# A low-rank product's moving operand packed from 260 columns to 228

**Profiler page.** One profiled execution on the slowest core, in us unless ns is written; L12 is line 12 of the kernel. 1 busy time (PEld: TensorE's weight loads), 2 busy tenths in 40 slices (PEclk: granted clock), 3 DMA queues, 4 the chain that ended last, 5 costly groups with the idle time before them and its releaser, 6 DMA issues.

```text
span 2270.0 us, 49193 instructions
## 1 busy us (share of the span) xinstructions
PE 2197.9 (97%) x15855; PEld 1662.0 (73%) x15855; DVE 1988.9 (88%) x4440; ACT 1364.6 (60%) x2719; POOL 1089.4 (48%) x888
## 2 busy tenths in 40 slices
PE   5499999999999999999999999999999999999997
PEld 3377777777777777777777777777777777777775
DVE  5788988988988988898898898898898889889885
ACT  1466666665665665665666666666565566566653
POOL 4544544545444544544554454544554454455442
PEclk9699999999999999999999999999999999999998
DMA  4233233233233223323323323323322332332330
GB/s 127 42 43 36 37 46 44 27 45 46 26 44 46 27 43 46 28 42 46 33 37 46 40 31 45 46 25 44 46 26 43 46 27 42 46 29 41 46 19 10
DMA packets 51186, 91.52 MB, mean 40 GB/s; under 512 B 15252, under 2 KB 15348, under 8 KB 51160
## 3 DMA queue, kind: packets, MB, share of 16 engines
q1 hardware_dynamic: 46112, 89.60, 31.5%
q10 hardware_dynamic: 5048, 1.59, 0.3%
HBM read 57.22 MB, written 16.78 MB: 33 GB/s over the span
## 4 chain that ended last, share of the span: by engine, by line
PE 95%; DVE 3%; issue 0%; ACTq 0%; POOL 0%; ACT 0%; DMA 0%; POOLq 0%; DVEq 0%
PE pair_r L752 11%; PE pair_r L754 10%; PE pair_r L753 10%; PE pair_a L767 6%; PE pair_a L904 5%; PE pair_o L746 4%; PE pair_o L962 3%; PE pair_r L790 3%; PE pair_r L746 3%; PE pair_o L775 3%; PE pair_o L782 3%; PE pair_o L963 3%; PE pair_o L966 3%; PE pair_a L798 3%; PE pair_o L805 2%; PE pair_o L897 2%
## 5 line engine op out<-in xcount | busy, mean ns | idle before, releaser
L467 POOL TENSOR_TENSOR gate_lo<-gate_l,gate_hi 128x512 fp32r<-128x512 f32 x128 | 163.9, 1303 | 301.7 <-ACT gate_hi L615 301.7
L453 POOL TENSOR_TENSOR rs_a<-var_a,minus_half 128x2 f32<-128x2 f32 x64 | 45.0, 704 | 385.1 <-DVE var_a L1129 385.1
L573 ACT CAST xhat_hi<-pair_o 128x512 fp32r<-128x512 f32 x64 | 37.4, 585 | 234.4 <-PE pair_o L746 234.4
L657 ACT ACTIVATE v_e<-pair_r,onehot_rs 128x512 f32<-128x512 f32 x256 | 155.0, 689 | 14.5 <-PE pair_a L904 13.3
L499 POOL TENSOR_TENSOR state<-state,dec_first 128x1280 f32<-128x1280 f32 x64 | 149.4, 2335 | 14.0 <-DVE dec_first L1314 9.8
L475 POOL TENSOR_TENSOR kt<-k,e1m 128x512 f32<-128x512 f32 x64 | 83.8, 1310 | 136.2 <-ACT e1m L635 136.2
L597 ACT ACTIVATE gate_l<-gate_l 128x1024 f32<-128x1024 f32 x64 | 67.9, 1061 | 110.2 <-DVE gate_l L1163 110.2
L485 POOL TENSOR_TENSOR o_rs<-o_var,minus_half 128x8 f32<-128x8 f32 x64 | 128.7, 2010 | 6.9
L483 POOL TENSOR_TENSOR o<-o,g_silu 128x512 f32<-128x512 f32 x64 | 81.9, 1279 | 100.8 <-ACT q L649 100.8
L904 PE MATMUL pair_a<-v_e,kt 128*64 128x256 f32 x1024 | 125.4, 387 | 3.5 <-DVE o L1231 3.5
L904 PEld LDWEIGHTS pair_a<-v_e,kt 128*64 128x64 f32 x1024 | 68.0, 137 | 79.0 <-issue 47.6
(11 more groups left out here) (382 smaller groups left out, 7766.4 us busy)
## 6 DMA issues: line engine op xcount, KB each, us to landing
ctx<-in_ctx SPq DMA_DIRECT2D x64, 512.0 KB, 3.6
xs<-in_x SPq DMA_DIRECT2D x64, 256.0 KB, 3.7
depool_last<-depool SPq DMA_DIRECT2D x64, 256.0 KB, 11.2
out<-x_late SPq DMA_DIRECT2D x64, 256.0 KB, 2.2
k<-e1m SPq DMA_DIRECT2D x128, 2.0 KB, 1.7
ctx<-in_L_xattn_W_in SPq DMA_DIRECT2D x1, 1024.0 KB, 6.3
k<-gate_l SPq DMA_DIRECT2D x64, 2.0 KB, 1.7
q<-in_L_ffn_Wq SPq DMA_DIRECT2D x2, 256.0 KB, 7.6
```

Of the source, the lines that this page charges most:

```text
L467: g.tensor_tensor(gate_lo[:, z, :], gate_l[:, z, :], gate_hi[:, z, :].bitcast(F32), ALU.subtract).then_inc(s[lo], 1)
L657: last = sc.mul(v_e[:, e, :], bank[3][:, :], onehot_rs[:, e:e + 1])
```

**Starting point.**

| what | before |
| --- | --- |
| time, median of 3 | 2268.08 us (2267.24 to 2268.49) |
| profiled execution: its time / its span | 2271.72 us / 2270.0 us |
| PE (matmul) busy | 2197.9 us, 97% of the span |
| PEld (weight load) busy | 1662.0 us, 73% |
| DVE busy | 1988.9 us, 88% |
| ACT / POOL busy | 1364.6 us, 60% / 1089.4 us, 48% |
| granted TensorE clock | 0.986 of full speed |
| low-rank matmuls, 128x260 moving | 3 groups of 256: 72.5, 73.0 and 72.6 us busy, mean 283, 285 and 284 ns |

**Task.**

```python
LORA, GATE_LR, N_EXP = 64, 16, 4
q2 = x @ Wqa @ Wqb            # Wqa (512, 64)
k2 = softmax(x @ Wka @ Wkb)   # Wka (512, 64)
g = x @ Wga @ Wgb             # Wga (512, 64)
gk1 = log_sigmoid(x @ Wg1a @ Wg1b + bg1) / 16   # Wg1a (512, 16)
gk2 = log_sigmoid(x @ Wg2a @ Wg2b + bg2) / 16   # Wg2a (512, 16)
e = softmax(x @ We)           # We (512, 4)
```

**Modification.** The two gate matrices of 16 columns move together (from columns 192 and 224 to 192 and 208), the four router columns follow at once, and all uses of 2 * P = 256 as the end of the low-rank columns become LOW = 3 * 64 + 2 * 16 = 224. The product has 228 columns where it had 260.

```diff
+LOW = 3 * LORA + 2 * GLR
...
-        low_hi, low_lo = (sb(n, [P, KC, 2 * P + NE], F32R) for n in ("low_hi", "low_lo"))
+        low_hi, low_lo = (sb(n, [P, KC, LOW + NE], F32R) for n in ("low_hi", "low_lo"))
...
             for c0, w, src in ((0, LORA, wqa), (LORA, LORA, wka), (P, LORA, wga), (P + 64, GLR, wg1a),
-                               (P + 96, GLR, wg2a)):
+                               (P + 64 + GLR, GLR, wg2a)):
...
-            sc.copy(low_hi[:, :, 0:2 * P], w_low)
-            sc.copy(low_hi[:, :, 2 * P:2 * P + NE], we_s[:, :, :]).then_inc(s["weights_rounded"], 1)
+            sc.copy(low_hi[:, :, 0:LOW], w_low[:, :, 0:LOW])
+            sc.copy(low_hi[:, :, LOW:LOW + NE], we_s[:, :, :]).then_inc(s["weights_rounded"], 1)
...
                     for k in range(KC):
-                        last = times(bank[1][:, 0:2 * P + NE], xn_hi, xn_lo, low_hi, low_lo, k)
+                        last = times(bank[1][:, 0:LOW + NE], xn_hi, xn_lo, low_hi, low_lo, k)
...
-            ve.tensor_tensor(low_lo[:, :, 0:2 * P], w_low, low_hi[:, :, 0:2 * P].bitcast(F32), ALU.subtract)
-            then(ve.tensor_tensor(low_lo[:, :, 2 * P:2 * P + NE], we_s[:, :, :],
-                                  low_hi[:, :, 2 * P:2 * P + NE].bitcast(F32), ALU.subtract))
+            ve.tensor_tensor(low_lo[:, :, 0:LOW], w_low[:, :, 0:LOW], low_hi[:, :, 0:LOW].bitcast(F32), ALU.subtract)
+            then(ve.tensor_tensor(low_lo[:, :, LOW:LOW + NE], we_s[:, :, :],
+                                  low_hi[:, :, LOW:LOW + NE].bitcast(F32), ALU.subtract))
...
-                                                bank[1][:, 192 + 32 * z:208 + 32 * z].unsqueeze(1).to_broadcast([P, 3, GLR]),
+                                                bank[1][:, 192 + GLR * z:192 + GLR * (z + 1)].unsqueeze(1).to_broadcast([P, 3, GLR]),
...
-                    logits = bank[1][:, 2 * P:2 * P + NE]
+                    logits = bank[1][:, LOW:LOW + NE]
```

**Predicted.** TensorE was taken to bound the kernel; 768 low-rank matmuls keeping a pace of 118 to 122 ns gain 0 to 3 us, nothing added, other engines' changes only nanoseconds, so 2266 us, range 2255 to 2330.

**After the run.** Run time stayed within half a per cent, down by 0.38%.

The changed kernel takes 2258.91 us (median of 5 runs, 2257.18 to 2261.51) where the kernel before took 2268.08 us: a ratio of 0.9962, 95% interval 0.9948 to 0.9975. It is 9.2 us faster.

A forecast was written before the change was run, and what follows sets the result against it.

The forecast's parts named there:

- the size of the floor: Low-rank product on TensorE: the pace of its matmuls stays at 118 to 122 ns, a gain of 0 to 3 us.
- TensorE bounds the kernel: Chain that ended last is 95% PE, so the low-rank product's gain or loss passes nearly whole into the time.
- shorter streams would meet the load of the next weights: Low-rank matmuls: at 228 moving columns the next weight load, about 102 ns, outlasts the streaming, 95 ns.
- the stream of 228 columns: Low-rank matmul on TensorE: 228 moving columns take 228/2.4 = 95 ns.
- The 102 ns: Load path on TensorE: 128 weight columns occupy it about 102 ns, at 0.80 ns a column.
- the slower ends: Low-rank product falling to the plain fp32 rate, 2466 us, or loading and streaming in turn, 2326 us; slower by over 0.2%: 0.33.
- within 0.2%: Whole kernel: time changes by no more than 0.2% either way; chance 0.42.
- The plain sum by columns: Low-rank product: moving columns alone set the pace, 15 ns less for each of 768 matmuls, 11.5 us, giving 2256.6 us.
- The feared ends: Two ways the low-rank product could end slower, 2466 us and about 2326 us; slower by over 0.2%: chance 0.33.
- a fall to the rate of plain fp32: Low-rank fp32r matmuls narrower than 260 columns take 380 ns each, adding 768 x 258 ns: 2466 us; no separate chance.
- load and stream one after the other: Low-rank matmuls: weight load and streaming do not overlap, 102 + 95 ns each, about 2326 us; no separate chance.

**Why the prediction was close in time and wrong in the size of the floor.**

The main cause of the outcome: one matmul of the low-rank product now starts 111.3 ns behind the last instead of 121.7 ns (below, the distance), because its moving operand is shorter, and it stops there because loads of 128 columns of fp32r weights follow one another no closer than about 111.6 ns (below, the floor). Across the 63 products between the first and the last that makes 7.9 us, and that stretch of the trace is 7.4 us shorter. Cutting the moving columns on to 196 or 132 left the kernel at 2257.99 and 2259.49 us; halving the weight columns as well, at 132 moving columns, brought it to 2225.14 us.

- That TensorE bounds the kernel and passes what the product saves into the end was right: 7.9 us less by the distances, 7.4 us less in the stretch, with TensorE at 96% of the chain that ended last.
- That shorter streams would meet the load of the next weights was right, and so was the claim that at 228 columns the load is the longer one: with the weights cut to 64 columns and all 228 moving columns kept, the distance fell from 111.2 to 105.5 ns (first product left out in both, as it ran at half the granted clock in one of them).
- The step that failed is the size of the floor. The prediction held that the distance "stays at 118 to 122 ns, a gain of 0 to 3 us in all". The floor is 111.6 to 111.7 ns at 228, 196 and 132 columns, with the short first distance of each product left out. The gain for each matmul was therefore 10.4 ns, not 0 to 4. The prediction's own terms did not give 118 to 122 ns either: it put the load at 102 ns and the stream of 228 columns at 95, and no term stood for the 16 to 20 ns on top. The 122 ns at 260 columns were taken over as if the load already held them up; but the moving columns take 0.468 ns each here, so 260 take 121.7 ns by themselves. They meet the floor only at about 111.6/0.468 = 238 columns (an estimate from these distances). Of the 32 columns cut, some 22 were paid back and the other 10 lay below the floor.
- The 102 ns were too low as well. They came from weight loads of 128 and 64 columns said to be in the same format, 188 and 137 ns. The 64-column ones belong to a product of plain fp32: its 8 matmuls a tile leave 1024 records over 64 tiles, two for each. The fp32r loads of 128 and 64 columns measured later last 192 and 135 ns, 0.89 ns a column, which makes 114 ns for 128 columns and not 102.
- So the time forecast, 2266 us with no change that matters, was 7 us too high; the range of 2255 to 2330 us, wide for the sake of the slower ends, held the measured 2258.91 us near its lower end; and the forecast of "within 0.2%" as likeliest was wrong, since the measured 0.38% has an interval of 0.25 to 0.52%. The plain sum by columns, 2256.6 us, which the prediction set aside, was nearer: it counts no floor, and so takes 122 - 15 = 107 ns where 111.3 were measured, 768 x 4.3 ns = 3.3 us too little.
- The feared ends did not come. With a fall to the rate of plain fp32 the kernel would have taken 2466 us by the prediction's sum; at 228, 196 and 132 columns each matmul is still one record, of about 274 ns, and starts in the mean no more than 112 ns behind the last. With load and stream one after the other it would have taken 2326 us by the same kind of sum; each load starts while the matmul ahead of it streams.
- The gain in the times, 9.2 us, is larger than what the product explains, and 2.8 us of the 10.2 us between the two profiled executions lie ahead of the first product. Kernels with that same start-up came to their first product between 90.6 and 94.5 us, so this remainder may be scatter; that was not tested by itself. The kernel before, measured again in twelve later runs, had a median of 2266.18 us, 1.9 us under its 2268.08 us, which is more than the 1.3 us by which 9.2 exceeds 7.9.

The page "TensorE: Matmul & The Clock Gate" of the Trainium skill, section "LDWEIGHTS (loading the stationary operand)", gives the load as columns/1.2 ns, whatever the number of rows. That is 107 ns for 128 columns, an estimate by the page's rule, and the traces, with loads about 112 ns apart, agree within 5%.

The same page, in "The mechanism" of its part on packing small matmuls, says that a load is pulled ahead of matmuls in flight when its row group does not conflict or when it goes to the background weight buffer, and its list there allows the overlap only where the row group differs. The traces here differ from the list: all loads of this product fill 128 rows, and yet they start with, or during, the matmul ahead of them, 0.11 us apart. The measurement decides; which buffer a load goes to, no run here shows.

**What to carry to other kernels.**

In this kernel the distance between back-to-back matmuls with new weights each time was the longer of two: the moving columns and the load of the next weights. Find both before pricing a narrower operand. A trace of a wide product gives the first, as distance over columns (here 0.468 ns); the floor is seen where a narrow product has its loads at a fixed pace (here 111.6 ns for 128 fp32r weight columns). Below the meeting point, here about 238 columns, narrower moving operands brought nothing, and a narrower weight load did: 34 us at 132 columns.

**What was not expected of the hardware.**

Where the load did not set the distance, the time for a moving column was 0.46 to 0.47 ns at 132, 228 and 260 columns, at a granted clock of 1.00. That is 11 to 14% above 1/2.4 = 0.417 ns, which one column in each cycle of 2.4 GHz would take, and no run here shows what the rest is. It isn't the same at every width: the fp32r products of 512 columns in these traces have starts 229 to 234 ns apart (medians of the query product and of the output product), 0.45 to 0.46 ns a column. And with weights of 128 columns an fp32r matmul of 132 moving columns keeps the engine as long as one of 228: 111.7 ns against 111.6, the first distance of each product left out.
